# Head 0's first gathers reordered, and head 1's first factors moved ahead of ScalarE's transfers

**Trace summary.** One profiled execution on the slowest core, in us unless ns is written; L12 is line 12 of the kernel. 1 busy time (PEld: TensorE's weight loads), 2 busy tenths in 40 slices (PEclk: granted clock), 3 DMA queues, 4 the chain that ended last, 5 costly groups with the idle time before them and its releaser, 6 DMA issues.

```text
span 1044.9 us, 19144 instructions
## 1 busy us (share of the span) xinstructions
PE 970.9 (93%) x6694; PEld 535.6 (51%) x6694; DVE 828.7 (79%) x1490; ACT 837.6 (80%) x1602; POOL 399.2 (38%) x505
## 2 busy tenths in 40 slices
PE   3479999999999999999999999999999889999997
PEld 1244454444445444444444444444453367777885
DVE  4387898888888888888888888887887668686854
ACT  4327888888888888889888988886787779797985
POOL 0364444444454454445444444542116213131313
PEclk9668999999999999999999999998999899999998
DMA  3763536262553635254363525439230030304040
GB/s 96 132 116 58 116 63 117 60 119 59 100 103 67 125 61 117 58 104 90 69 128 69 104 60 113 85 75 200 54 110 4 1 82 5 89 3 90 1 92 11
DMA packets 32800, 83.66 MB, mean 80 GB/s; under 512 B 10952, under 2 KB 17744, under 8 KB 26304
## 3 DMA queue, kind: packets, MB, share of 16 engines
q1 hardware_dynamic: 31256, 79.99, 37.4%
q10 hardware_dynamic: 1448, 2.45, 1.1%
HBM read 15.98 MB, written 1.11 MB: 16 GB/s over the span
## 4 chain that ended last, share of the span: by engine, by line
PE 68%; ACT 20%; DVE 5%; issue 4%; ACTq 2%; DMA 1%; POOL 0%; SPq 0%; POOLq 0%; DVEq 0%
PE PV L820 19%; PE B L787 15%; ACT probs L664 15%; PE A L754 9%; PE A L935 3%; PE A L936 2%; PE B L935 2%; PE A L937 2%; PE B L937 2%; PE B L936 2%; ACT parts L549 2%; PE B L798 2%; PE B L725 1%; PE B L904 1%; DMA stageQ<-nmT 1%
## 5 line engine op out<-in xcount | busy, mean ns | idle before, releaser
L664 ACT ACTIVATE probs<-B 128x512 f32<-128x512 f32 x1024 | 533.4, 599 | 78.9 <-PE B L787 78.3
L1086 DVE TENSOR_REDUCE mx<-A 128x1 f32<-128x1024 f32 x256 | 313.3, 1224 | 125.0 <-PE A L754 123.4
L787 PE MATMUL B<-stageQ,stageK 50*128 50x512 f32 (+2 forms) x1280 | 371.4, 398 | 6.9 <-ACT probs L664 4.0
L754 PE MATMUL A<-stageK,stageQ 48*128 48x512 f32 (+2 forms) x1536 | 315.2, 381 | 6.1 <-DVE mx L1086 3.1
L787 PEld LDWEIGHTS B<-stageQ,stageK 50*128 50x128 f32 x1280 | 190.3, 192 | 179.7 <-ACT probs L664 112.5
L820 PE MATMUL PV<-probs,vh 128*32 128x512 f32 x2048 | 276.7, 613 | 0.0
L1093 DVE TENSOR_REDUCE mx<-A 128x1 f32<-128x896 f32 x256 | 276.4, 1080 | 0.0
L754 PEld LDWEIGHTS A<-stageK,stageQ 48*128 48x128 f32 x1536 | 192.1, 193 | 30.0 <-DVE mx L1098 6.6
L480 POOL CAST nmp<-nm 128x4 fp32r<-128x4 f32 x64 | 11.9, 186 | 346.7 <-DVE nm L1105 346.7
L798 PE MATMUL B<-ident,dm 64*128 64x64 f32 x512 | 122.2, 239 | 15.4 <-ACT nmT L647 10.0
L534 POOL TENSOR_TENSOR yacc<-yacc,ytmp 128x512 f32<-128x512 f32 x28 | 49.0, 1751 | 172.9 <-DVE ytmp L1210 172.8
(11 more groups left out here) (148 smaller groups left out, 990.8 us busy)
## 6 DMA issues: line engine op xcount, KB each, us to landing
stageK<-parts SPq DMA_DIRECT2D x62, 320.0 KB, 5.3
stageQ<-parts SPq DMA_DIRECT2D x63, 256.0 KB, 3.3
stageK<-parts SPq DMA_DIRECT2D x62, 160.0 KB, 5.7
stageQ<-parts SPq DMA_DIRECT2D x63, 128.0 KB, 3.6
stageQ<-nmT SPq DMA_DIRECT2D x256, 4.0 KB
parts<-in_w SPq DMA_DIRECT2D x2, 2048.0 KB, 9.8
stageQ<-parts SPq DMA_DIRECT2D x63, 64.0 KB, 3.2
gates_a<-scratch SPq DMA_DIRECT2D x2, 1536.0 KB, 14.1
```

Source lines behind the costliest of these rows:

```text
L664: act.activation(probs[:, (BT * t + c) % PROBS, :], B[e % BRING][:, :], ACT.Exp)\
L754: return pe.matmul(out_, query_rows(k, i, v, DOT, P * r, P), key_rows(k, j, v, DOT, c0, cn), start=True, stop=True, skip_group_check=True)
L787: return pe.matmul(out_, key_rows(k, j, v, SHIFTED, P * r, P), query_rows(k, i, v, SHIFTED, c0, cn), start=True, stop=True, skip_group_che ...
L1086: dve.tensor_reduce(mx[:, n % 2, r, 0:1], A[0][:, :], AX.X, ALU.max).then_inc(a_free, 1)
```

**Timings so far.**

| | before |
|---|---|
| median of 3 runs | 1045.05 us (1043.02 to 1045.41) |
| the profiled execution's own time | 1046.69 us |
| its span | 1044.9 us |
| TensorE busy (matmul) | 970.9 us, 93% |
| ScalarE busy | 837.6 us, 80% |
| VectorE busy | 828.7 us, 79% |
| GpSimd busy | 399.2 us, 38% |

**Computes.**

```python
q, k, v = proj(Wq, bq), proj(Wk, bk), proj(Wv, bv)          # (16 heads, 2048, 8)
scores = q @ k.T / sqrt(8)
mask = sum_n softmax(mix)[h, n] * clip(decay[h, n], 0.01, 0.9999) ** abs(t_q - t_k)
probs = softmax(scores * mask)                               # per head, 2048 x 2048
x = x + (probs @ v) @ Wo.T + bo
x = x + experts(layernorm(x))
```

**Patch.** Head 0's keys are gathered in pieces by variant, in four sets, one for each query block; set i holds the variants that block i needs and earlier sets do not hold, and each set has a semaphore that TensorE waits for at the start of the block. SyncE issues the queries and sets of blocks 0, 2 and 3 (32 transfers where there were 16), ScalarE those of block 1 (8, as before). ScalarE makes head 1's projection, base and factors, and head 0's decay powers, in front of its transfers. GpSimd multiplies head 1's factors and makes their high parts in front of, or between, the mask and the values of head 0. One more useless product is added on TensorE, behind the first of head 1's high parts.

```diff
+FIRST_KEYS = (((0, 2, V), (1, 1, 2), (2, 0, 1), (3, 0, 1)), ((1, 2, V), (0, 1, 2)),
+              ((2, 2, V), (3, 1, 2), (0, 0, 1), (1, 0, 1)), ((3, 2, V), (2, 1, 2)))
...
-        first_k, first_q = sem("first_k"), sem("first_q")
+        first_q = sem("first_q")
+        first_k = [sem(f"first_k{i}") for i in range(NB)]
...
+        def wait_first_keys(eng, i):
+            eng.wait_ge(first_k[i], 16 * 2 * len(FIRST_KEYS[i]))
         def wait_keys(eng, k):
-            eng.wait_ge(gk[k % 2], 16 * (2 * NB * (k // 2 + 1) - (NB if k % 2 == 0 else 0)))
             if k == 0:
-                eng.wait_ge(first_k, 16 * NB)
+                for i in range(NB):
+                    wait_first_keys(eng, i)
+            else:
+                eng.wait_ge(gk[k % 2], 16 * 2 * NB * (k // 2 + k % 2))
...
-        def keys(eng, k, j, landed):
+        def keys(eng, k, j, landed, v0=0, v1=V):
             s, p0, c0, src = k % 2, HALF * half_of(j), V * (j % 2), parts[k % 2]
             r0 = 2 * ROWS * j + 1
-            eng.dma_start(stageK[s][p0:p0 + 2 * ROWS, c0:c0 + V, :].bitcast(F32),
-                          src[r0:r0 + 2 * ROWS - 1:2, :, :, :]).then_inc(landed, 16)
-            eng.dma_start(stageK[s][p0 + 2 * ROWS:p0 + DOT, c0:c0 + V, :].bitcast(F32),
-                          src[r0:r0 + 2 * ROWS - 1:2, 0, :, :]).then_inc(landed, 16)
+            eng.dma_start(stageK[s][p0:p0 + 2 * ROWS, c0 + v0:c0 + v1, :].bitcast(F32),
+                          src[r0:r0 + 2 * ROWS - 1:2, :, v0:v1, :]).then_inc(landed, 16)
+            eng.dma_start(stageK[s][p0 + 2 * ROWS:p0 + DOT, c0 + v0:c0 + v1, :].bitcast(F32),
+                          src[r0:r0 + 2 * ROWS - 1:2, 0, v0:v1, :]).then_inc(landed, 16)
+
+        def first_keys(eng, i):
+            for j, v0, v1 in FIRST_KEYS[i]:
+                keys(eng, 0, j, first_k[i], v0, v1)
...
             sp.wait_ge(parts_ready, V)
-            for j in range(2):
-                keys(sp, 0, j, gk[0])
-            queries(sp, 0, 0, gq[0][0])
-            for b in range(2, NB):
+            for b in (0, 2, 3):
                 queries(sp, 0, b, gq[0][b])
+                first_keys(sp, b)
...
+            pool.wait_ge(parts_ready, V)
+            for v in range(LV):
+                scale_factor(1, v)
             mask(0)
+            for v in range(V):
+                high_part(1, v)
             pool.wait_ge(v_ready, NB)
             pool.wait_ge(ones_set, 3)
             values(0)
-            pool.wait_ge(parts_ready, V)
-            for v in range(LV):
-                scale_factor(1, v)
-            for v in range(V):
-                high_part(1, v)
             for v in range(V):
                 low_part(1, v, v)
...
-            act.wait_ge(parts_ready, V)
-            for j in range(2, NB):
-                keys(act, 0, j, first_k)
-            queries(act, 0, 1, first_q)
-            powers(0)
             act.wait_ge(normed, T)
             projections(1)
             mixed(1)
             for v in range(LV):
                 factor(1, v)
+            powers(0)
+            act.wait_ge(parts_ready, V)
+            queries(act, 0, 1, first_q)
+            first_keys(act, 1)
             powers(1)
...
-                if q == 0:
+                if k >= 1 and q == 0:
                     wait_keys(pe, k)
                 if r == 0:
+                    if k == 0:
+                        wait_first_keys(pe, i)
                     wait_queries(pe, k, i)
...
             for v in range(LV):
                 pe.wait_ge(xs_ready, LV + v + 1)
                 busy(1)
+            pe.wait_ge(hi_ready, V + 1)
+            busy(1)
```

**Predicted.** The prediction took the opening, where TensorE waits for the first scores, as what the change shortens, with TensorE's pace bounding the rest. A saving of 6.5 to 8 us stays: 1045 less 7.5 is 1037.5 us, range 1033 to 1043.

**After the run.** Change in run time: -0.4%.

| | before | after |
|---|---|---|
| median of 20 runs | 1045.39 us (1042.25 to 1051.39) | 1040.96 us (1034.59 to 1048.04) |
| ratio, 95% interval | | 0.996 [0.9943, 0.9977], that is 2.4 to 6.0 us faster |
| the profiled execution's span | 1044.9 us | 1040.4 us |
| first A on TensorE | 54.03 us | 47.43 us |
| first B on TensorE | 73.03 us | 66.72 us |

The account below looks back on a forecast made before the run.

Parts of the forecast that it names:

- Why the first A was late before: TensorE's opening: warming products tied to head 1's factors, late behind ScalarE's eight transfers, hold the first A until 54.03 us.
- That the order is not enough: TensorE's opening: the first A also waits for all of head 0's keys, which move at 168 to 176 GB/s.
- When the data land: Both gather queues: 1.92 MB at 176 GB/s, about 11 us from 32.2 us, release the first A at 44 to 47 us.
- What holds the first B: SyncE's queue: 32 head 0 transfers, then eight queries, put the maxima rows near 62 us and B at 65 to 67.
- That what is saved stays saved: Behind B: TensorE keeps its old pace, 93% busy, so the 6.5 to 8 us saved remain at the end.
- The way to the other side: SyncE's small transfers and longer queue delay maxima rows and head 1's gathers: B at 75 us or later, kernel 1047; slower by over 0.3%: 0.06.

**Why the prediction was right or wrong.**

The main cause of the measured outcome is an earlier opening. TensorE's first product for the row maxima (A) is no longer held by useless warming products until 54 us, nor by the landing of all of head 0's keys, which alone would have held it until 51 us; it starts at 47.43 us and no longer at 54.03, and the first product for the probabilities (B) at 66.72 us and no longer at 73.03. The 6.3 us at B came out again in a second pair of traces (6.1 us), and the median of the whole kernel fell by 4.4 us, by 0.2 to 0.6%.

- **Why the first A was late before.** The prediction said that useless warming products, tied to the multiplication of head 1's factors, hold the first A, and that these factors come late because ScalarE first issues eight transfers. That was right. With ScalarE's and GpSimd's order changed alone, the warming products ended at 41.8 us and not at 54 us. With the gathers changed alone, the first A still followed the warming products without a gap, at 52.01 us.
- **That the order is not enough.** The prediction said that behind the tie stands the landing of head 0's keys. Right: with the order changed and the keys gathered whole, the first A waited 9.35 us for data and started at 51.10 us. Neither part alone moved it by more than 3 us, both together by 6.6 us.
- **When the data land.** It said 44 to 47 us, 8 to 9 us earlier than before; it was 47.43 us, 6.6 us earlier. This is the term that was mis-sized in the opening, by 1.4 to 2.4 us. The prediction moved 1.92 MB at the 176 GB/s of the kernel before; the changed kernel moved 152 GB/s from 32 to 44 us, and by an estimate the same bytes take 12.6 us at that rate and 10.9 us at the other, 1.7 us more. That the second queue slows the landing was right: with ScalarE's transfers held back until block 0's keys had landed, the first A started at 41.78 us, and the last piece took 1.93 us to land, where with both queues the first A came 4.4 us behind its issue.
- **What holds the first B.** The prediction said SyncE's longer program, which issues the maxima rows (the negated maxima that B needs) near 62 us, with B at 65 to 67 us. The rows were issued at 62.39 us, straight behind SyncE's other transfers, as it said, and B came at 66.72 us, but the wait was another. In the changed kernel the chain from the first A to the first B is seven steps of VectorE's maxima, with TensorE's projection for head 2 between them, 19.3 us in all (19.0 us before), and B did not wait for the rows. That the time of B came out in the range by another wait is partly luck: the two waits end within 0.4 us of each other. With the second queue held back and the first A at 41.78 us, B was at 66.37 us behind 2.88 us of idle time, by the program for the rows, and the median was 1040.76 us, no different from the change's 1040.96. So an earlier first A got in this way gains only 0.35 us at B; another way to it was not run. The prediction also took B to start 0.4 us before the first probabilities; the trace of before has 0.66 us.
- **That what is saved stays saved.** The prediction took 6.5 to 8 us, 7.5 in the sum; B moved by 6.1 to 6.3 us, and the medians by 4.4 and 5.0 us in two comparisons. So the sum is some 3 us too large, of which about 1.3 us lie in the opening. The first interval (2.4 to 6.0 us) ends just short of 6.1, the second (2.4 to 7.5 us) holds it. In the traces the lead at the end was 4.5 and 8.6 us, 6.6 on average, and the stages behind the opening differ from run to run by several us with the granted clock. Taken together, 50 runs of kernels whose B starts within 0.7 us of each other (the change twice, without the added product, with the second queue later) lie 5.0 us below 80 runs of the kernel before by their means, with an estimated 95% interval of 4.0 to 6.0 us. So a loss of some 1 us behind B is likely; no place where it would be lost was found, and its cause stays open.
- **The way to the other side**, small transfers that delay the maxima rows past the gain, did not come: 40 transfers instead of 24 stand ahead of the rows on SyncE's queue, most at 0.59 us, and the rows were still issued 4.0 us earlier than before. Before the change SyncE stood idle from 48.2 to 60.5 us, until GpSimd had made head 1's last part; the 16 more transfers fill that gap, and head 1's parts are made at 49.2 us.
- **The added useless product** did nothing that the times show: without it the first A was at 47.49 us, B at 66.78 us, and the median 1040.71 us.

**What to carry to other kernels.**

Where several waits end close together, take each of them away alone before pricing their sum: here each part was worth 2.0 to 2.6 us at the first B and both were worth 6.3, and the next limit stood 0.4 us behind. A start of a pipeline that waits for data can gain by gathering in the order of need; here a second queue on the same DMA engines held the first A back by 5.65 us, though holding that queue back won only 0.35 us at the first B, because the next limit stood close behind. Compare the starts of fixed milestones in two traces before comparing spans: the milestones of this opening repeat within 0.4 us, while the times of one and the same kernel differ by up to 13 us.

**What the runs showed of the hardware.**

- **A ScalarE transfer did not wait for the activations that stand ahead of it in the program.** In the changed kernel the activations of head 1 run until 35.65 us (base at 31.89 us, factors to 35.07 us, then decay powers), and ScalarE's queue begins to issue the transfers behind them at 32.25 us, when their data were made. Moving 4 us of work in front of the transfers cost these little: the last was issued by 41.77 us, and by 41.70 us with the same 864 KB on this queue and the work behind the transfers. With the keys gathered whole (1440 KB) it was 44.2 us with the work in front and 43.7 us with the work behind.
- **The time of an execution goes with the granted clock.** Over the 20 runs of the change the fastest (1034.59 us) had a mean granted clock of 0.978, the slowest (1048.04 us) 0.963; the correlation over all 20 is -0.90. In the traces the clock stands at 0.50 (the 1.2 GHz level) when B begins, and reaches 1.00 (2.4 GHz) some 12.5 us later in the trace of the whole change, 14.5 us in its second trace and 19 us in that without the added product, though all three do the same work from the first A on, within 0.4 us of each other. In both traces of the kernel before it was 14 us.
- **The cost of issuing a transfer depends on what is under way.** It took 0.59 to 0.67 us on SyncE from 41.79 to 50.76 us, once ScalarE's queue had gone quiet, and up to 1.66 us while both queues were issuing (34.56 us). With ScalarE's transfers held back, the first sixteen on SyncE took 0.59 to 0.67 us each; the fourth of them, which took the 1.66 us, then took 0.62 us. The other queue is not the only cause: single ones took 1.17 us (50.80 us) and up to 1.82 us (70.94 us) when SyncE issued alone.
